# A DLRM tower with one-hot lookups: where the wanted row numbers come from

**Profiler page.** The page is one execution under the profiler, slowest core; times in us unless marked ns, Lnnn a source line. Parts: engine busy times, 40 slices in busy tenths (PEclk is TensorE's granted clock), DMA queues, the critical chain, the costliest instruction groups (busy, mean ns, idle before and its releaser), DMA issues.

```text
span 429.1 us, 8378 instructions
## 1 busy us (share of the span) xinstructions
PE 374.2 (87%) x3156; PEld 361.4 (84%) x3156; DVE 212.6 (50%) x214; ACT 193.8 (45%) x283; POOL 286.4 (67%) x296
## 2 busy tenths in 40 slices
PE   0786588888999999999998999899999999999646
PEld 0685478787998899889997999799988998899546
DVE  2559248665655565546555473737464655341000
ACT  2222436443654455544545455454544654454202
POOL 6788748777777777777777778777777777730000
PEclk9999689999999999999999999999999999999959
DMA  4448514343434343334334342525242424230210
GB/s 122 166 163 219 148 33 84 86 99 89 102 78 97 86 86 97 78 96 88 92 73 107 72 107 51 117 60 120 54 107 73 106 68 99 79 75 28 36 35 1
DMA packets 71284, 38.36 MB, mean 89 GB/s; under 512 B 56357, under 2 KB 64869, under 8 KB 71266
## 3 DMA queue, kind: packets, MB, share of 16 engines
q1 hardware_dynamic: 62050, 19.21, 19.6%
q0 software_dynamic: 9216, 18.89, 17.3%
HBM read 32.10 MB, written 8.86 MB: 95 GB/s over the span
## 4 chain that ended last, share of the span: by engine, by line
PE 78%; DMA 8%; ACT 7%; SPq 5%; issue 2%; ACTq 0%
PE ps_t L629 29%; PE ps_g L661 23%; PE ps_m L690 9%; PE ps_t L649 6%; DMA gout<-in_tbl_dram 6%; PE ps_m L700 5%; ACT featT L499 4%; SPq L285 3%; ACT featT L491 2%; PE ps_t L690 2%; PE ps_id L612 2%; PE ps_m L709 1%; SPq L277 1%; DMA gram_lanes_dram<-gout 1%; DMA z_raw<-gram_pairs_dram 1%
## 5 line engine op out<-in xcount | busy, mean ns | idle before, releaser
L369 POOL DMA_INDIRECT emb<-in_tbl_dram,idx x288 | 285.5, 991 | 93.7 <-issue 85.9
L402 DVE TENSOR_TENSOR onehot<-ps_id,row 125x1024 fp32r<-125x1024 f32 (+3 forms) x136 | 153.2, 1186 | 58.3 <-PE ps_id L612 58.3
L629 PE MATMUL ps_t<-onehot,tab_h 125*128 125x256 f32 (+1 forms) x562 | 148.3, 300 | 12.5 <-DVE tab_l L413 8.7
L629 PE MATMUL ps_t<-onehot,tab_l 125*128 125x256 f32 (+1 forms) x562 | 142.4, 290 | 0.0
L629 PEld LDWEIGHTS ps_t<-onehot,tab_h 125*128 125x128 f32 x562 | 112.6, 200 | 14.5 <-issue 12.5
L629 PEld LDWEIGHTS ps_t<-onehot,tab_l 125*128 125x128 f32 x562 | 112.8, 201 | 0.2
L661 PE MATMUL ps_g<-featT 128*108 128x108 f32 x1024 | 101.7, 261 | 3.7 <-ACT featT L491 3.7
L661 PEld LDWEIGHTS ps_g<-featT 128*108 128x108 f32 x1024 | 100.8, 177 | 4.8 <-ACT featT L491 4.4
L491 ACT COPY featT<-ps_t 128x512 f32<-128x512 f32 (+1 forms) x96 | 90.5, 1030 | 1.7 <-PE ps_t L649 1.3
L499 ACT COPY featT<-ps_t 128x256 f32<-128x256 f32 x64 | 38.3, 710 | 103.7 <-PE ps_t L629 103.7
L420 DVE COPY gout<-ps_g 108x864 f32<-108x864 f32 x32 | 33.9, 1058 | 92.9 <-PE ps_g L661 92.9
(11 more groups left out here) (43 smaller groups left out, 155.9 us busy)
## 6 DMA issues: line engine op xcount, KB each, us to landing
gram_lanes_dram<-gout SPq DMA_DIRECT2D x64, 91.1 KB
emb<-in_tbl_dram,idx POOLq DMA_INDIRECT x288, 2.6
z_raw<-gram_pairs_dram SPq DMA_DIRECT2D x16, 175.5 KB
gram_pairs_dram<-gram_lanes_dram SPq DMA_DIRECT2D x16, 169.0 KB
gout<-in_tbl_dram SPq DMA_DIRECT2D x3, 500.0 KB
emb<-in_r_dense_features_dram SPq DMA_DIRECT2D x16, 64.0 KB, 2.0
featT<-in_tbl_dram SPq DMA_DIRECT2D x2, 500.0 KB
early<-in_tbl_dram SPq DMA_DIRECT2D x2, 500.0 KB
```

The source lines that it names most:

```text
L369: pool.indirect_dma_start(emb[:, b, k, x, :], None, tables[n - 1][:, :], bass.IndirectOffsetOnAxis(ap=idx[:, b, n - 1:n], axis=0),).then_i ...
L402: nc.vector.tensor_tensor(onehot[:, buffer(x, e), 0:c, 0:w].bitcast(fp32r), numbers, mine, ALU.is_equal).then_inc(s_onehot, 1)
L629: last = nc.tensor.matmul(out, part[:, FIRST[x] + e * c + k, :].bitcast(fp32r), onehot[:, buffer(x, e), k, 0:width(x, i)].bitcast(fp32r), ...
```

**Timings so far.**

| | value |
|---|---|
| median of 3 runs | 431.15 us |
| the profiled execution, its own time | 430.96 us |
| its span | 429.1 us |
| TensorE busy | 374.2 us, 87% |
| VectorE busy | 212.6 us, 50% |
| ScalarE busy | 193.8 us, 45% |
| GpSimd busy | 286.4 us, 67% |
| spread matmuls (L612) | x128, 14.0 us busy |
| Gram matmuls (L661) | x1024 (16 to a unit), 101.7 us busy |
| one-hots (L402), 125x1024 and smaller | x136, 153.2 us busy |
| one subtraction of two 125x1024 operands in SBUF (L413) | 1.23 us |
| DMA, mean rate from 10.7 to 42.9 us | 166, 163 and 219 GB/s in three slices |
| TensorE's granted clock, mean | 0.975 |

**Reference program.**

```python
e = stack([tbl_f[ids[:, f]] for f in range(26)], axis=1)
combined = concatenate([dense[:, None, :], e], axis=1)         # 2048 x 27 x 128
inter = einsum('bnd,bmd->bnm', combined, combined)[:, triu_i, triu_j]   # 351 pairs
h = concatenate([dense, inter, dense], axis=1)                 # 2048 x 607
h = relu(h @ W_top1 + b_top1)                                  # 512
h = relu(h @ W_top2 + b_top2)                                  # 256
y = h @ W_top3                                                 # 2048 x 1
```

**Patch.** The wanted row numbers of the eight looked-up features are handed over as an additional input, `looked_ids` (8 x 2048, int32, in the order of the tiles). SyncE loads them two positions at a time with a DMA whose partition step is zero, so that 125 partitions get the same numbers, into the SBUF tile `numbers`, which has one place for each position. VectorE compares int32 with int32, both in SBUF. The spread matmuls, `ps_id`, the fp16 tiles and their casts go, the loads at the start stand in another order, and the second part of W_dense is loaded into `h2`.

```diff
+LOOK_A, LOOK_B = (4, 6, 11, 13), (16, 17, 18, 19)
...
-        ids_all = sb("ids_all", [P, TILES, F], i32)
-        ids16 = sb("ids16", [P, NL, TILES], fp16)
+        numbers = sb("numbers", [LP, NL, 2 * P], i32)
...
-        early = sb("early", [P, (ZC + 2) * H1])
+        early = sb("early", [P, (ZC + 1) * H1])
...
+        w_dense2 = h2[:].rearrange("p c s -> p (c s)")
...
-        ps_id = pb("ps_id", [P, 2, 2 * P])
...
+            def load_numbers(k, i):
+                x, before = 2 * k, turn(2 * k, i) - NL
+                if not static(before) or before >= 0:
+                    reach(s_onehot, HALF * (before + 2))
+                t0, n = tiles_of(x, i)[0][0], width(x, i)
+                source = looked_ids.rearrange("x (u t p) -> x u t p", t=TILES, p=P)
+                source = source[x:x + 2, 0, bass.ds(t0, n // P), :].rearrange("x t p -> x (t p)")
+                sp.dma_start(numbers[:, x:x + 2, 0:n], source.unsqueeze(0).to_broadcast([LP, 2, n])
+                             ).then_inc(s_numbers[k], 16)
+
             load_idx(0, 0)
+            load_numbers(2, -1)
+            load_table(4)
             load_dense(0, 0)
-            sp.dma_start(ids_all[:], ids.rearrange("(p t) f -> p t f", t=TILES)).then_inc(s_ids, 16)
-            for x in range(NA, NL):
-                load_table(x)
+            load_table(5)
+            load_numbers(3, -1)
+            load_table(6)
+            load_table(7)
             load_idx(0, 1)
             load_dense(0, 1)
-            for x in range(NA):
-                load_table(x)
+            load_numbers(0, 0)
+            load_table(0)
+            load_table(1)
+            load_numbers(1, 0)
+            load_table(2)
+            load_table(3)
+            load_numbers(2, 0)
+            load_numbers(3, 0)
...
             sp.dma_start(w_raw[0:ZP, 0:ZC, :], W1p).then_inc(s_w1, 16)
-            for x in range(2):
-                sp.dma_start(w_raw[:, ZC + x, :], W1d[x]).then_inc(s_w1, 16)
+            sp.dma_start(w_raw[:, ZC, :], W1d[0]).then_inc(s_w1, 16)
+            sp.dma_start(w_dense2, W1d[1]).then_inc(s_w1, 16)
...
             load_idx(1, 1)
             load_dense(1, 1)
+            load_numbers(0, 1)
+            load_numbers(1, 1)
             rearrange_gram(0, 1)
             with sp.Fori(1, PAIRS - 1) as i:
                 load_idx(i + 1, 0)
                 load_dense(i + 1, 0)
+                load_numbers(2, i)
+                load_numbers(3, i)
                 rearrange_gram(i, 0)
                 load_idx(i + 1, 1)
                 load_dense(i + 1, 1)
+                load_numbers(0, i + 1)
+                load_numbers(1, i + 1)
                 rearrange_gram(i, 1)
+            load_numbers(2, PAIRS - 1)
+            load_numbers(3, PAIRS - 1)
             rearrange_gram(PAIRS - 1, 0)
...
             def one_hot(x, i, e):
                 if e == 0 and x % 2 == 0:
-                    dve.wait_ge(s_id, turn(x, i) // 2 + 1 if static(i) else NL // 2 * (i + 1) + (x - NA) // 2 + 1)
+                    dve.wait_ge(s_numbers[x // 2], 16 * (i + 1 + (x >= NA)))
...
-                numbers = ps_id[0:LP, x % 2, 0:w].unsqueeze(1).to_broadcast(shape)
-                mine = row[:, SIZES.index(LC[x]), e * c:(e + 1) * c].unsqueeze(2).to_broadcast(shape)
-                nc.vector.tensor_tensor(onehot[:, buffer(x, e), 0:c, 0:w].bitcast(fp32r), numbers, mine,
+                wanted = numbers[:, x, 0:w].unsqueeze(1).to_broadcast(shape)
+                mine = row_i[:, SIZES.index(LC[x]), e * c:(e + 1) * c].unsqueeze(2).to_broadcast(shape)
+                nc.vector.tensor_tensor(onehot[:, buffer(x, e), 0:c, 0:w].bitcast(fp32r), wanted, mine,
                                         ALU.is_equal).then_inc(s_onehot, 1)
...
-            def spread_ids(x0, i):
-                if not static(turn(x0, i)) or turn(x0, i):
-                    pe.wait_ge(s_onehot, HALF * turn(x0, i))
-                for x in (x0, x0 + 1):
-                    for h, (t, _) in enumerate(tiles_of(x, i)):
-                        last = nc.tensor.matmul(ps_id[:, x % 2, h * P:(h + 1) * P],
-                                                ids16[:, x, bass.ds(t, 1)].to_broadcast([P, P]),
-                                                ident16[:], start=True, stop=True)
-                last.then_inc(s_id, 1)
...
                 for e in range(HALF):
-                    if e and x % 2 == 0 and not (final(i) and x + 2 >= NL):
-                        spread_ids((x + 2) % NL, i + (x + 2) // NL)
                     pe.wait_ge(s_onehot, half(x, i, e) + 1)
...
+    laid['looked_ids'] = _np.stack([_np.asarray(inputs['ids'])[:, n - 1].reshape(P, -1).T.reshape(-1)
+                                    for n in LOOK_A + LOOK_B])
```

More of the change, by code:

```diff
@@ L29, in weight_rows, with dlrm_tower_kernel @@
     return rows
-def dlrm_tower_kernel(nc, dense, ids, tables, W1p, W1d, b1, W2, b2, W3, scr1, scr2, y):
-    fp32, fp32r, fp16, i32 = mybir.dt.float32, mybir.dt.float32r, mybir.dt.float16, mybir.dt.int32
+def dlrm_tower_kernel(nc, dense, ids, looked_ids, tables, W1p, W1d, b1, W2, b2, W3, scr1, scr2, y):
+    fp32, fp32r, i32 = mybir.dt.float32, mybir.dt.float32r, mybir.dt.int32
     ALU = mybir.AluOpType
@@ L48, in dlrm_tower_kernel @@
     LP = 125
-    A, BB = (4, 6, 11, 13), (16, 17, 18, 19)
+    A, BB = LOOK_A, LOOK_B
     LOOK = A + BB
@@ L104, in dlrm_tower_kernel @@
         ident = sb("ident", [P, P])
-        ident16 = sb("ident16", [P, P], fp16)
         w1_h = sb("w1_h", [P, ZC + 1, H1])
@@ L111, in dlrm_tower_kernel @@
         b2_sb = sb("b2_sb", [P, HC2])
-        early = sb("early", [P, (ZC + 2) * H1])
-        w_raw = early[:].rearrange("p (z h) -> p z h", z=ZC + 2)
+        early = sb("early", [P, (ZC + 1) * H1])
+        w_raw = early[:].rearrange("p (z h) -> p z h", z=ZC + 1)
         h1 = early[:, 0:HC1 * 2 * P].rearrange("p (c s) -> p c s", c=HC1)
@@ L120, in dlrm_tower_kernel @@
         row_i = sb("row_i", [LP, len(SIZES), MAXC], i32)
-        row = sb("row", [LP, len(SIZES), MAXC])
-        ids_all = sb("ids_all", [P, TILES, F], i32)
-        ids16 = sb("ids16", [P, NL, TILES], fp16)
+        numbers = sb("numbers", [LP, NL, 2 * P], i32)
         onehot = sb("onehot", [LP, RING, MAXH, 2 * P])
@@ L147, in dlrm_tower_kernel @@
         ps_m = pb("ps_m", [P, BANK])
-        ps_id = pb("ps_id", [P, 2, 2 * P])
-        s_w1, s_w2, s_ids = sem("s_w1"), sem("s_w2"), sem("s_ids")
+        s_w1, s_w2 = sem("s_w1"), sem("s_w2")
+        s_numbers = [sem(f"s_numbers{k}") for k in range(NL // 2)]
         s_table = [sem(f"s_table{x}") for x in range(NL)]
@@ L156, in dlrm_tower_kernel @@
         s_scr1, s_scr2, s_zld, s_out = sem("s_scr1"), sem("s_scr2"), sem("s_zld"), sem("s_out")
-        s_ident0, s_ident, s_ident16, s_row0, s_row, s_ids16, s_wsum = (
-            sem(n) for n in ("s_ident0", "s_ident", "s_ident16", "s_row0", "s_row", "s_ids16", "s_wsum"))
+        s_ident0, s_ident, s_row0, s_wsum = (sem(n) for n in ("s_ident0", "s_ident", "s_row0", "s_wsum"))
         s_w1_h, s_w1_l = sem("s_w1_h"), sem("s_w1_l")
@@ L163, in dlrm_tower_kernel @@
         s_tr, s_gram, s_p1, s_p2, s_py = (sem(n) for n in ("s_tr", "s_gram", "s_p1", "s_p2", "s_py"))
-        s_id, s_onehot, s_half = sem("s_id"), sem("s_onehot"), sem("s_half")
+        s_onehot, s_half = sem("s_onehot"), sem("s_half")
         s_use = sem("s_use")
@@ L381, in _ @@
         def _(dve):
[L382 to L390, removed]
+            dve.wait_ge(s_row0, len(SIZES))
             def one_hot(x, i, e):
                 if e == 0 and x % 2 == 0:
-                    dve.wait_ge(s_id, turn(x, i) // 2 + 1 if static(i) else NL // 2 * (i + 1) + (x - NA) // 2 + 1)
+                    dve.wait_ge(s_numbers[x // 2], 16 * (i + 1 + (x >= NA)))
                 before = half_before(x, i, e)
@@ L435, in sum_weights @@
                 dve.wait_ge(s_w1, 48)
-                nc.vector.tensor_tensor(w_raw[:, ZC, :], w_raw[:, ZC, :], w_raw[:, ZC + 1, :], ALU.add).then_inc(s_wsum, 1)
+                nc.vector.tensor_tensor(w_raw[:, ZC, :], w_raw[:, ZC, :], w_dense2, ALU.add).then_inc(s_wsum, 1)
             def split_weights():
@@ L602, in _ @@
         def _(pe):
-            pe.wait_ge(s_ident16, 1)
-            pe.wait_ge(s_ids16, NL)
-            def spread_ids(x0, i):
-                if not static(turn(x0, i)) or turn(x0, i):
-                    pe.wait_ge(s_onehot, HALF * turn(x0, i))
-                for x in (x0, x0 + 1):
-                    for h, (t, _) in enumerate(tiles_of(x, i)):
-                        last = nc.tensor.matmul(ps_id[:, x % 2, h * P:(h + 1) * P],
-                                                ids16[:, x, bass.ds(t, 1)].to_broadcast([P, P]),
-                                                ident16[:], start=True, stop=True)
-                last.then_inc(s_id, 1)
+            pe.wait_ge(s_ident, 1)
             def lookup(x, i, bank):
@@ L711, in layer3 @@
                 last.then_inc(s_py, 1)
```

(5 more changed lines are left out.)

**Predicted.** TensorE was taken to bound the kernel between 200 and 400 us, with a new loop then closing through SyncE. The sum was 431 + 36 + 4 + 3 - 1 = 473 us, range 450 to 487, chance of slower 0.87.

**Effect.** Slower: a run takes 28.5% more time than it did.

The changed kernel took 554.54 us (median of 4 runs, 552.35 to 555.08), the kernel before 431.32 us in the same comparison. The ratio is 1.285, with a 95% interval from 1.281 to 1.290: 123 us slower.

What follows compares the result with a forecast made beforehand.

Steps and rivals of the forecast that it cites:

- this loop: From one SyncE rearrangement to the next: late number loads delay one-hots, Gram unit 0 and TensorE's unit 2; binds in 14 tiles.
- the size of the loop: Per tile, about 25 us against 22.5 before; 14 x 2.6 is 36 us, about 4 more in the first two.
- Landing: Number loads in the loop: they land about 2.8 us after they are sent for.
- TensorE after its wait: In the loop, after the one-hots: 1.1 us for unit 0 and 1.6 of TensorE for unit 2.
- SyncE up to the loads: SyncE's queue from the start of a rearrangement until the next numbers are sent for: 12.0 us of the loop.
- One-hots: VectorE's one-hots, made once the numbers have landed: 4.7 us of the loop.
- the rest: End of the loop: 1.6 us of TensorE for unit 3 and 1.0 for the last copy.
- the start: Number loads ahead of the last table, about 0.5 MB more at some 165 GB/s, add 3 us.
- the operands: VectorE's one-hots: int32 from SBUF should cost VectorE the same, as the table subtraction took 1.23 us.
- what the spreads are worth: On TensorE: some 30 spreads of 0.24 us, about 7 us at most; mostly hidden, 1 us left.

**Why the prediction was right in its way and wrong in its size.**

**The main cause.** The number loads stand in SyncE's order behind the rearrangement of the tile before, and VectorE's one-hots stand ahead of the Gram copies. This ties the Gram stage of a tile to that of the tile before in a loop of 30.3 us a tile, where the kernel before needed 22.2; 14 tiles of it are 113 of the 124 us. With the loads sent one tile earlier the kernel took 498.4 in place of 554.5 us, and VectorE's wait for them fell from 205.8 to 8.1 us. What was left beyond the kernel before was nearly all a second effect, gathers held up by the one-hots: with the loads early and the lanes' own row numbers in PSUM in place of SBUF it took 435.7 us. With the row numbers in PSUM alone it took 553.7, so the place of the loads comes first.

**Right: the mechanism and the way.** The forecast named this loop, its members and the 14 tiles, from the kernel before alone: numbers sent for too late, one-hots behind them, Gram unit 0 behind those, TensorE's unit 2 waiting. All show in the trace, and TensorE waited 14 times, 87.8 us in all.

**Wrong: the size of the loop, 25 us forecast and 30.3 measured.** It failed at these terms; the measured parts are those of a tile in the middle of the changed kernel, where no mean is named:

- Landing, from sending the numbers to the first one-hot that needs them: 2.8 us forecast, 6.0 measured. This is the largest miss, 3.2 us a tile or 45 us. It was taken from copies that land within 2.1 us of their issue, and it was not borne out for two broadcasts of 250 KB each. With a separate copy of the numbers for each partition in DRAM the landing was 4.9 us and the kernel took 533.8 us; with only one load in flight it was 4.8. What the rest is stays open, as neither run came down to 2.8 and the two were not joined. With 128 partitions in place of 125 it stayed at 6.0.
- TensorE after its wait: 2.7 us forecast from the copy of unit 0 to that of unit 2, 4.4 measured, where the kernel before took 3.0. The forecast took TensorE at full clock, but when it went on after 7.6 us of idle time the granted clock was 0.50. Two Gram units took 5.1 us there, and four took 6.2 before.
- SyncE up to the loads: 12.0 forecast, 12.6 in the mean of 14. One-hots 4.7 against 4.6, the rest 2.6 against 2.8: right.

The measured parts sum to 30.4 us, those of the forecast to 24.8. That is 2.3 us over the 22.5 of a tile, and the forecast counted 2.6, a slip of 4 us over 14 tiles towards the measured time. It allowed 40 us for the loop in all, and it cost 113: 73 of the 81 us by which the forecast of 473 us fell short.

**Wrong: the start, 3 us forecast and 10.8 measured.** The loads ahead of the last table were counted by their bytes at the tables' rate, and that price did not hold. Each table waits for its landing until ScalarE rounds it. ScalarE's first and last of these, in the kernel before and then in the changed one:

```profile
9.75 1.05 ACT L485 CAST tab_h<-featT 125x1024 fp32r<-125x1024 f32 x1 [7.72 <-DMA featT<-in_tbl_dram]
45.30 1.04 ACT L485 CAST tab_h<-gout 125x1024 fp32r<-125x1024 f32 x1 [5.37 <-DMA gout<-in_tbl_dram]
```

```profile
14.22 1.04 ACT L503 CAST tab_h<-featT 125x1024 fp32r<-125x1024 f32 x1 [12.19 <-DMA featT<-in_tbl_dram]
56.59 1.04 ACT L503 CAST tab_h<-gout 125x1024 fp32r<-125x1024 f32 x1 [3.69 <-DMA gout<-in_tbl_dram]
```

The first table, with one broadcast sent ahead of it, came 4.5 us later, and the last, with four, 11.3. No run left them out of the start alone, so what a broadcast costs a table there stays open. In five other kernels with the broadcasts in the same places at the start (one of them to 128 partitions) the first rearrangement began between 73.0 and 76.8 us, so 5 to 11 us is the surer figure.

**Wrong by omission: the operands.** The forecast said that int32 in SBUF costs VectorE the same. It does, 1190 against 1186 ns, but it costs GpSimd. In the kernel with the loads early, 22 of the 73 gathers that start while a one-hot runs took over 1.5 us in place of 0.94, most of them 1.96; with the lanes' row numbers in PSUM none of 113 took over 0.96. In the changed kernel this cost nothing that stands clear of the scatter (553.7 us with the row numbers in PSUM alone), since the loop hid it; with the loads early it cost 63. It could have been read from the kernel before, at its start, where the table subtraction has two operands in SBUF. VectorE's subtraction, then GpSimd's gathers:

```profile
10.83 1.23 DVE L413 TENSOR_TENSOR tab_l<-featT,tab_h 125x1024 fp32r<-125x1024 f32 x1 [3.76 <-ACT tab_h L485]
```

```profile
9.94 0.94 POOL L369 DMA_INDIRECT emb<-in_tbl_dram,idx  x1 [0.30 <-issue]
11.19 1.68 POOL L369 DMA_INDIRECT emb<-in_tbl_dram,idx  x1 [0.30 <-issue]
```

The gather that starts under the subtraction takes 1.68 us, the one before it 0.94. The Trainium skill, "SBUF — State Buffer", section "Who interferes with whom", says that a VectorE instruction with two SBUF inputs contends with a GpSimd instruction that reads SBUF. By that rule the gathers, which read their indices there, are held up. The traces agree: each of the 12 gathers over 1.5 us in the kernel before, and of the 14 with early loads and row numbers in PSUM, overlaps a VectorE instruction with two SBUF operands. But not every gather that overlaps one is held up.

**Half right: what the spreads are worth.** The forecast gave 7 us at most, if nothing else takes TensorE's place. With loads early and row numbers in PSUM, two tiles in the middle took 44.3 us in place of 45.1, close to the 0.96 us of four spreads, but towards the end TensorE began to wait for gathers:

```profile
PE ps_t L660 <- DMA emb<-in_tbl_dram,idx: 5.2, 3, 2.0
```

GpSimd needs 18 gathers of 1.25 us, 22.5 us a tile, in that kernel and in the one before: it was as full as TensorE, which the forecast did not say. At 44.3 us for two tiles it falls behind by 0.7 us, until TensorE has to wait for it. From the first rearrangement on that run gained 1.3 us (360.5 against 361.8), and it lost 6.0 at the start, so it ended at 1.012 of the kernel before.

**What to carry to other kernels.**

A load that has just become necessary is as late as the last wait ahead of it in its engine's queue: follow that queue from wait to wait, and where the load's reader stands ahead of the very work that the queue waits for next, a loop closes whose length replaces the tile's. Size its parts as they will be in the loop: a broadcast as a broadcast, with the loads that fly beside it, and matmuls after a wait at the lower clock. Moving an operand from PSUM to SBUF was free for VectorE here and not for GpSimd's gathers. If a second engine is as full as the first, taking work from the first gives back almost nothing: 1.3 us here, where the spreads were worth 7 at most.

**What was not expected of the hardware.**

- Two DMAs of 250 KB that write the same 1 KB runs to 125 partitions delivered the first after 6.0 us; from different DRAM lines it took 4.9. In the 6.1 us of one such landing (307.02 to 313.16) the DMA engines were busy for 0.64 of the time, at 102 GB/s with the gathers. What else makes such a load slow is open.
- A broadcast delayed DRAM copies sent behind it on the same queue. From the issue of the second of two copies to the next step it took 2.8 us, and 4.2 in the mean (up to 4.9) when a broadcast was sent about 2.4 us ahead of the first of them.
- One-hots with two SBUF operands stretched some gathers from 0.94 to 1.96 us, and a gather that had just begun when a run of them started could last until they ended: 7.75 us from 358.10 under six one-hots from 358.14, 3.21 us from 252.97 under two from 253.01. With one operand in PSUM, gathers that started under one-hots stayed at 0.94 us, with the same loads in flight. Which of the gathers is held up is open.
